# Zeroing only the rows behind each expert's last one, instead of all expert rows, in a Hyena and mixture-of-experts kernel

**Profile.** One profiled execution on the slowest core, in us unless ns is written; L12 is line 12 of the kernel. 1 busy time (PEld: TensorE's weight loads), 2 busy tenths in 40 slices (PEclk: granted clock), 3 DMA queues, 4 the chain that ended last, 5 costly groups with the idle time before them and its releaser, 6 DMA issues.

```text
span 634.1 us, 11379 instructions
## 1 busy us (share of the span) xinstructions
PE 572.1 (90%) x3634; PEld 505.0 (80%) x3634; DVE 415.8 (66%) x1106; ACT 308.6 (49%) x567; POOL 300.7 (47%) x296
## 2 busy tenths in 40 slices
PE   5899999999999999999999898998798898999850
PEld 2879988989988899888888787887576677988740
DVE  6858996325422444335465897898887888776776
ACT  5460345456633566154466764665764733554310
POOL 5620036015510454246332468568547777777450
PEclk9999999999999999999999998998999999999985
DMA  7350099999999750233322222211422322333517
GB/s 228 122 232 34 2 214 139 141 146 141 142 146 142 160 175 1 67 87 87 87 83 83 52 80 87 86 41 38 131 46 70 89 64 71 104 89 86 175 40 263
DMA packets 80321, 67.71 MB, mean 107 GB/s; under 512 B 6965, under 2 KB 73078, under 8 KB 79463
## 3 DMA queue, kind: packets, MB, share of 16 engines
q1 hardware_dynamic: 75798, 57.85, 45.2%
q0 software_dynamic: 4320, 8.92, 4.1%
q10 hardware_dynamic: 146, 0.21, 0.1%
HBM read 34.05 MB, written 32.91 MB: 106 GB/s over the span
## 4 chain that ended last, share of the span: by engine, by line
PE 59%; DVE 13%; issue 13%; POOL 8%; ACT 4%; DMA 2%; POOLq 0%; SPq 0%; ACTq 0%; DVEq 0%
PE banks L1700 8%; PE banks L1702 7%; PE banks L1701 7%; PE banks L1811 6%; PE banks L1830 4%; PE banks L1918 4%; PE banks L2069 3%; PE banks L1800 3%; POOL arena L849 2%; PE banks L1786 2%; PE banks L1785 2%; PE banks L1821 2%; PE banks L2054 2%; POOL expert_rows L819 2%; DMA arena<-result_rows 1%
## 5 line engine op out<-in xcount | busy, mean ns | idle before, releaser
L834 POOL DMA_INDIRECT result_rows<-arena x71 | 69.0, 971 | 30.6 <-issue 17.7
L819 POOL DMA_INDIRECT expert_rows<-arena x64 | 63.6, 994 | 27.9 <-issue 17.6
L1375 DVE TENSOR_TENSOR arena<-banks,arena 128x512 f32<-128x512 f32 x64 | 41.2, 687 | 49.8 <-PE banks L1811 49.2
L849 POOL TENSOR_TENSOR arena<-arena 128x512 f32<-128x512 f32 x32 | 42.2, 1318 | 66.1 <-DVE arena L1526 66.0
L1526 DVE TENSOR_TENSOR arena<-banks,arena 128x512 f32<-128x512 f32 x48 | 33.1, 689 | 46.7 <-PE banks L1702 38.7
L1918 PEld LDWEIGHTS banks<-arena 128*128 128x128 f32 x384 | 49.6, 194 | 9.0 <-POOL arena L849 6.2
L1918 PE MATMUL banks<-arena 128*128 128x128 f32 x384 | 52.5, 280 | 4.2 <-POOL arena L849 4.1
L789 POOL TENSOR_TENSOR arena<-arena 128x256 f32<-128x256 f32 x32 | 23.3, 729 | 67.9 <-DVE arena L1375 67.7
L1811 PE MATMUL banks<-arena 128*128 128x128 f32 x384 | 50.9, 276 | 0.8 <-ACT arena L952 0.8
L1101 ACT ACTIVATE arena<-banks 128x512 f32<-128x512 f32 x48 | 28.8, 599 | 39.7 <-PE banks L1702 33.0
L1811 PEld LDWEIGHTS banks<-arena 128*128 128x128 f32 x384 | 46.6, 192 | 1.5 <-ACT arena L952 1.5
(11 more groups left out here) (277 smaller groups left out, 1643.8 us busy)
## 6 DMA issues: line engine op xcount, KB each, us to landing
expert_rows<-arena SPq DMA_DIRECT2D x12, 1430.0 KB, 30.7
arena<-expert_weights SPq DMA_DIRECT2D x64, 128.0 KB, 3.4
arena<-expert_rows SPq DMA_DIRECT2D x71, 65.0 KB, 2.0
arena<-result_rows SPq DMA_DIRECT2D x8, 512.0 KB, 6.0
arena<-in_x SPq DMA_DIRECT2D x4, 512.0 KB, 6.2
arena<-in_dft_f SPq DMA_DIRECT2D x1, 2048.0 KB, 8.8
normed_hi<-xnt_hi SPq DMA_DIRECT2D x1, 2048.0 KB, 6.3
normed_lo<-xnt_lo SPq DMA_DIRECT2D x1, 2048.0 KB, 10.8
```

Of the source, the lines that this page charges most:

```text
L819: pool.indirect_dma_start(out=xrows, out_offset=bass.IndirectOffsetOnAxis(ap=SLOT[:, k, t:t + 1], axis=0), in_=XNF[:, t, :], in_offset=Non ...
L834: pool.indirect_dma_start(out=yrows, out_offset=bass.IndirectOffsetOnAxis(ap=DEST[:, i, n:n + 1], axis=0), in_=YB[:, i % YBUFS, n, :], in_ ...
L849: nc.gpsimd.tensor_tensor(out=AM0[slot % 2], in0=AM0[slot % 2], in1=WB0[:, m, :], op=ALU.mult).then_inc(weighted, 1)
L1375: ins = nc.vector.tensor_tensor(out=dst[:, q % 2], in0=xs, in1=h, op=ALU.mult)
```

**Starting point.**

| what | before |
|---|---|
| time, median of 3 runs | 634.58 us (634.14 to 635.96) |
| time of the profiled execution | 635.91 us |
| its span | 634.1 us |
| TensorE busy | 572.1 us (90%) |
| VectorE, ScalarE, GpSimd busy | 415.8, 308.6, 300.7 us |
| mean granted TensorE clock | 0.975 of full speed |
| moved by DMA | 67.71 MB, of which the fill of `expert_rows` 12 x 1430 KB, issued from 80.3 to 198.1 us |
| 64 scatters into `expert_rows` | 63.6 us of GpSimd, the first at 374.4 us, the last at 533.7 us |
| last quarter's slots written | 513.84 to 514.01 us |

**Reference program.**

```python
x  = x + hyena(layernorm(x)) + moe0(layernorm(x))     # layer 0: long convolution by FFT, 8 experts, top 4
xn = layernorm(x)
x  = x + linear_attention(xn) + moe1(xn)              # layer 1

def moe1(x):                                          # 8 experts, top 2
    gate_hidden = einsum('nh,erh->ner', x, W_A)
    scores = sqrt(sum(gate_hidden**2, -1))
    topk_scores, topk_idx = top_k(scores, 2)
    g  = einsum('ner,efr->nef', gate_hidden, W_B)
    up = einsum('nh,efh->nef', x, W_up)
    y  = einsum('nef,ehf->neh', silu(g) * up, W_down)
    return sum over the two chosen experts of y * softmax(topk_scores)
```

**Change tried.** The fill of all 33792 rows of `expert_rows`, and the first scatter's wait for it, go. Each expert's room grows by one block of 128 rows. With the last quarter's counts VectorE copies each expert's next free row as an integer. SyncE, before the load of pair 17, waits for the four quarters' slots, reads the eight numbers into a register one after the other, and writes 128 zero rows from each of them on, eight times 128 for the last expert: fifteen writes. The first load of the last stage waits for all fifteen.

```diff
-XROWS = 8 * SCAP + 8 * P
+SPAN = SCAP + P
+TAIL = 8
+CLEAR_BEFORE = 17
+XROWS = 8 * SPAN + TAIL * P
...
-ZPARTS = 12
...
+        END_ROW = view(region(8), 8).bitcast(I32)
...
@@ SyncE
-            sp.wait_ge(fill_set, 4)
-            to = xrows.rearrange("(p n r) d -> p n r d", p=P, n=ZPARTS)
-            for n in range(ZPARTS):
-                sp.dma_start(to[:, n], ZERO.unsqueeze(1).broadcast_to((P, XROWS // P // ZPARTS, RW)))\
-                  .then_inc(xrows_zero, 16)
...
+            def clear_ends():
+
+                sp.wait_ge(fill_set, 4)
+                sp.wait_ge(slot_in, NBT)
+                for e in range(E1):
+                    row = sp.value_load(END_ROW[0:1, e:e + 1], min_val=0, max_val=XROWS - TAIL * P)
+                    for n in range(TAIL if e == E1 - 1 else 1):
+                        sp.dma_start(xrows[bass.ds(row + P * n, P), :], ZERO).then_inc(ends_zero, 16)
+
             def load_rows(i):
+                if i == CLEAR_BEFORE:
+                    clear_ends()
                 if opens_stage(i):
+                    if stage_of(i) == NBT - 1:
+                        sp.wait_ge(ends_zero, 16 * (E1 - 1 + TAIL))
                     sp.wait_ge(table_in, stage_of(i) + 1)
                     sp.wait_ge(rows_out[stage_of(i)], 16 * 2 * BT)
@@ GpSimd, scatter
-                    if i == 0:
-                        pool.wait_ge(xrows_zero, 16 * ZPARTS)
@@ VectorE, slots
                 nc.vector.tensor_copy(XNF[:, ts, D], PLACE[:, ts])
+                if bt == NBT - 1:
+                    nc.vector.tensor_copy(END_ROW, CARRY)
                 nc.vector.tensor_copy(SLOT[:, :, ts], SLOTF[:, :, ts]).then_inc(slot_in, 1)
@@ constants
-        "steps": np.concatenate([np.arange(32), SCAP * np.arange(8), SCAP * np.arange(8), [1] * 7, [1 - E1], [1] * 7, [0]]),
+        "steps": np.concatenate([np.arange(32), SPAN * np.arange(8), SPAN * np.arange(8), [1] * 7, [1 - E1], [1] * 7, [0]]),
```

More of the change, by code:

```diff
@@ L443, in hyena_moe_program @@
         pool_set = sem("pool_set")
-        xrows_zero = sem("xrows_zero")
+        ends_zero = sem("ends_zero")
         kv_mm = sem("kv_mm")
```

**Effect.** Run time stayed within half a per cent, up by 0.41%.

The changed kernel takes 637.86 us (median of 10 runs, 636.66 to 638.81), the kernel before 635.01 us (median of 10, 634.14 to 636.16). The ratio is 1.0041, with a 95% interval of 1.0029 to 1.0053: slower by 0.3 to 0.5%, 2.6 us by the ratio (0.0041 x 635.01) and 2.85 us by the medians. The profiled execution took 637.89 us, with a span of 636.0 us against 634.1.

What follows compares the result with a forecast made beforehand. The prediction took TensorE, not DMA, to bound the kernel where the fill runs. A gain of 0 to 1 us, writes within the slack and 0.17 us for VectorE's copy summed to minus 0.3 us: 634.3 us, range 632.4 to 636.8.

Steps and rivals of the forecast that it cites:

- The fill cost nothing: From 80 to about 220 us TensorE, not DMA, bounds the kernel; leaving out the fill gains 0 to 1 us.
- The price of the writes: On SyncE's queue ahead of pair 17's load: about 1.1 us per read with an issue, fifteen at most 17 us.
- The opening of the last stage: Stage 3 opens only after the last scatter, at 536.7 us, when the zeros have landed.
- the slack: Pair 17's load lands by 534 us, TensorE turns it at 538.29 us, so some 4 us remain.
- the ring: Row loads before TensorE's turns: five deep, so pair 17's turn was counted from pair 12's at 515.16 us.
- The strongest way to the other side: Issues cost 1.9 us each, pair 17 lands at 545, TensorE stalls some 6, half recovered: 637.5 us; slower by over 0.3%: 0.15.

**Why the prediction was wrong.**

The forecast was no change, 634.3 us with a range of 632.4 to 636.8; measured were 637.86 us against 635.01, a ratio of 1.0041 (1.0029 to 1.0053).

**The main cause.** The fifteen writes of zero rows hold SyncE's queue for 12.8 us in front of the load of pair 17, which therefore goes out at 528.43 us instead of 516.19. TensorE turns pair 17 1.4 us late (532.12 instead of 530.70 us); the step from pair 16's turn to pair 17's took 5.86 us instead of 4.33. With the same bytes written by 8 issues instead of 15 the kernel took 635.29 us, ratio 1.0007 (0.9997 to 1.0018), with that step back at 4.33 us, and with 30 issues 651.01 us, ratio 1.0254. With the fill put back and no writes it took 635.41 us, with the fill and the fifteen writes 637.03 us. It is the time on the queue, not the traffic, that costs.

**"The fill cost nothing" held.** The forecast read from the stretch of the fill that TensorE was busy 38.85 of 40 us with none of its waits naming a DMA, and allowed 0 to 1 us of gain. Without the fill TensorE is busy for the same 38.85 us. Before and after it is busy 167.65 us between 80 and 252 us, though the DMA share fell from 1.02 to 0.11. One argument for it was weak: the stretch with little DMA that the forecast compared, 222 to 252 us, is not the same work. Half of TensorE's time from 120 to 160 us (19.0 us, L1785 and L1786, a dense product of the forward transform) has no part in it. With the fill put back beside the writes the kernel took 637.03 us, ratio 1.0033 (1.0022 to 1.0044), which can't be told from the changed kernel's.

**The price of the writes was right, on the safe side.** At most 17 us, less for the seven without a register read; they took 12.8. By that price the load was to be issued by 531 us and land by 534. It was issued at 528.43, and TensorE went on at 532.12. The opening of the last stage held too: its first load goes out at 537.34 us instead of 536.73, and no turn waits for it.

**The step that failed was the slack.** The forecast said that the ring is five deep and, "counted from the turn of pair 12 at 515.16 us", that TensorE turns pair 17 at 538.29 us, which left 4 us. The turn at 515.16 us is that of pair 14, and pair 17 is turned at 530.70 us. A load waits for two things five pairs back: that TensorE has turned the pair, which the description of the kernel before names, and that VectorE has worked out where its results go (their places), which it does not. VectorE does the second after it has multiplied the pair's gate and up products, when TensorE turns the second pair after it. In the trace of the kernel before, the places of pair 12 (L1558, the thirteenth of 36) are written 0.06 us after the turn of pair 14 began at 515.16 us:

```profile
515.22 0.16 DVE L1558 TENSOR_TENSOR arena<-arena 128x2 int32<-128x2 f32 x1
```

The load of pair 17 follows at 516.19 us, so of the five buffers only three turns of lead are left, 14 to 17. SyncE's waits before its loads (L694) between 490 and 560 us in the kernel before had said so:

```profile
SPq L694 <- DVE arena L1558: 23.5, 12, 3.6
```

The columns are us in total, times and longest. The releaser of twelve waits is VectorE's line for the places (L1558), not TensorE's turn (L2025). Put right, the forecast's own numbers give the outcome: a load that lands by 534 us for a turn wanted at 530.70 is 3.3 us of waiting at most, so slower, at up to 637.9 us (634.6 + 3.3).

**The strongest way to the other side was named with the wrong condition.** It asked for 1.9 us per issue before TensorE would stall. They took 0.85 us each, and it stalled all the same. Its 637.5 us lie near the measured 637.86 by luck: it had the load land at 545 us for a turn wanted at 538.29, and the trace has it at 532.1 for a turn wanted at 530.70.

**The clock adds to it, by an amount that is known only in part.** TensorE's wait is 1.3 us in the changed kernel's profiled execution, while the medians lie 2.85 us apart. From pair 16's turn to the end the profiled execution takes 109.74 us, and that of the kernel before 107.73: 2.01 us more. Of these, 1.16 us are there at the turn of pair 34. The other 0.85 us come behind it, in a stretch with a lower granted clock; that they are all the clock's is not shown. Busy time by stretch of the changed kernel (each engine's busy us, TensorE's first, then the granted clock, the DMA share and GB/s):

```profile
594.00:598.00 4.00, 2.06 (x17) 1.76 (x17) 2.98 (x9) 1.19 (x2) 1.52 (x2) 1.00 1.09 371
598.00:602.00 4.00, 4.00 (x18) 3.31 (x17) 3.40 (x13) 1.19 (x3) 1.64 (x2) 0.59 0.33 111
```

and of the kernel before:

```profile
594.00:598.00 4.00, 1.85 (x16) 1.62 (x15) 3.79 (x14) 0.19 (x2) 0.57 (x1) 1.00 1.05 345
598.00:602.00 4.00, 4.00 (x32) 3.73 (x31) 3.79 (x14) 1.92 (x4) 2.00 (x2) 1.00 0.14 45
```

TensorE idled for about half of the first 4 us in both, and only in the changed kernel did it then get 0.59 of its clock; the step from pair 34 to 35 took 5.91 us instead of 4.32. So idle time of that length doesn't always bring the lower clock. In the traces of two other kernels that waited for the load of pair 17 it came soon after the stall: with 30 issues 0.64 for 5 us, with the fill beside the fifteen writes 0.68 from 535 to 540 us, and from pair 17 to 18 they took 5.00 and 5.12 us instead of 3.38.

The mean granted clocks of all executions say a little more. In the changed kernel and in the one with the fill and the fifteen writes, 6 of 24 executions have a mean clock of 0.973 or less; in the kernel before, the one with 8 issues and the one with the fill and no writes, none of 53, the lowest being 0.975. So a lower clock was more frequent with the stall, but didn't come each time. It is not the whole of the loss: at a mean clock of 0.980 or 0.981 the changed kernel's two spans are both 635.5 us, and those of the kernel before have a median of 633.5 us (seven, 632.9 to 634.3). Why one stall was followed by a lower clock and another was not stays open.

The Trainium skill ("TensorE: Matmul & The Clock Gate", Part 1: The HAM clock gate) gives 1.2 GHz for an idle array and 2.4 GHz for a busy one. The trace of the kernel with 30 issues agrees: over its 12 us of idle time the clock was 0.58 on average, 0.50 from 535 to 540 us, and it was back at 1.00 from 548 us on.

**What to carry to other kernels.**

Count slack on an in-order queue from the transfer itself to the instruction that uses it, for the very pair in question, and number the pairs from the first one. A ring's depth isn't its lead: what counts is the last wait in front of a refill, and the waits of the queue name it. A large transfer at a point where no engine waits for the queue can be cheaper than a small one where the queue feeds the critical engine: here 17.6 MB in 12 issues, spread over 118 us, cost nothing that could be measured, and 1 MB in fifteen issues cost 1.6 us or more. If the small ones must go there, merge them: the same 1 MB in 8 issues cost nothing that can be told from zero.

**What the runs showed of the hardware.**

The time on SyncE's queue went by the count and form of the issues, not by their bytes: 0.33 us for most issues of 128 rows of 520 B, 0.47 us for 64 of them, and 0.68 us for 1024 rows in one DMA (a single one). With the register arithmetic between them, writes of 128 rows followed each other in 0.53 us, and with a read of the row number in 1.1 us. Why 64 rows took longer than 128 stays open.

The Trainium skill ("DMA: Bandwidth & Descriptors", Issuing engines are not separate DMA queues) calls the sequencer's time to start a DMA "usually small relative to the DMA itself". For one transfer the trace agrees: 0.33 us against the 2.5 us in which pair 17's load, of the same size, landed. For a series it doesn't carry over, since the issues add up and the landings overlap: the fifteen held the queue for 12.8 us.

The 17.6 MB (33792 rows of 520 B) that the fill wrote to DRAM, with a DMA share of 1.18 from 80 to 220 us, took nothing measurable from the engines: between 80 and 252 us TensorE is busy 167.65 us with and without it, VectorE 77.99 and 77.99, ScalarE 90.97 and 90.96.
